# Splitting the row scatters around the first power and reordering the GNN stage of a fused GNN and expert kernel

## The edit

On GpSimd the eight scatters of a batch are given out in two groups of four, with the first power between them. On ScalarE the first two adjacency copies and the copy of the turned rows go ahead of the high half of the split, and the other two copies and the messages of tile 0 ahead of the copy of the turned halves. On VectorE the four gated products become a function of their own, which runs before the input variances and the low half; the het tile 0 moves out of the routing to a place behind the gated sum, with a wait that keeps it behind the previous batch's read of het. On TensorE the adjacency transposes 2 and 3 and the projection of tile 0 go ahead of the transposes of the halves, and the projection of tile 1 ahead of the logits.

```diff
@@ -436,13 +436,14 @@
                 pool.wait_ge(eps2, b + 1)
                 pool.tensor_tensor(rs2[:, p], pw2[:], mhalf[:, :, 0], ALU.pow).then_inc(rsq2, 1)
 
-            def scatter(half, par):
+            def scatter(half, par, first, last):
                 b, turn, p = back(half, par, 4)
-                pool.wait_ge(low_done, b + 1)
-                pool.wait_ge(high_done, b + 1)
-                pool.wait_ge(route, ROUTE * b + R_IDX)
-                pool.sem_inc(rows_go, 1)
-                for j in range(2 * T):
+                if first == 0:
+                    pool.wait_ge(low_done, b + 1)
+                    pool.wait_ge(high_done, b + 1)
+                    pool.wait_ge(route, ROUTE * b + R_IDX)
+                    pool.sem_inc(rows_go, 1)
+                for j in range(first, last):
                     pool.indirect_dma_start(rows, bass.IndirectOffsetOnAxis(ap=idx[:, p, j:j + 1], axis=0),
                                             xr[:, p, j % T].rearrange("p h d -> p (h d)"), None).then_inc(scattered[p], 16)
 
@@ -450,9 +451,11 @@
                 for par in range(2):
                     s0, s1, s2, s3, s4 = parts(back(half, par, 0)[0])
                     if s4:
-                        scatter(half, par)
+                        scatter(half, par, 0, T)
                     if s0:
                         rsqrt1(half, par)
+                    if s4:
+                        scatter(half, par, T, 2 * T)
                     if s2:
                         rsqrt2(half, par)
 
@@ -566,28 +569,27 @@
                         gap(half, par)
                     if s0:
                         degrees(half, par)
-                    if s3:
-                        high(half, par)
                     if s1:
                         adj_to_sbuf(half, par, 0)
                         adj_to_sbuf(half, par, 1)
                         xn_to_sbuf(half, par)
+                    if s3:
+                        high(half, par)
+                    if s1:
+                        adj_to_sbuf(half, par, 2)
+                        adj_to_sbuf(half, par, 3)
+                        messages(half, par, (0,))
                     if s3:
                         xc_to_sbuf(half, par)
                     if known(b) and b == NB + 2:
                         act.wait_ge(b1_out, 1)
                         act.wait_ge(adj_turned, T * NB)
                         shared_gelu(0, 0, True)
-                    if s1:
-                        adj_to_sbuf(half, par, 2)
                     if s2:
                         elu_floor(half, par)
-                    if s1:
-                        adj_to_sbuf(half, par, 3)
-                    if s2:
                         elu(half, par)
                     if s1:
-                        messages(half, par, (0, 1, 2, 3))
+                        messages(half, par, (1, 2, 3))
                     for n in cut_in(b):
                         cut_high(n)
                     if known(b) and b == 0:
@@ -691,22 +693,25 @@
             def het_tile(half, par, t):
                 b, turn, p = back(half, par, 1)
                 dve.wait_ge(th_done, T * b + t + 1)
-
+                if t == 0 and not (known(b) and b == 0):
+                    dve.wait_ge(mix, MIX * (b - 1) + MIX_OUT)
                 dve.scalar_tensor_tensor(out=het[:, t], in0=th[:, t], scalar=1.0, in1=ps[:, 3 + t % 2, D:2 * D],
                                          op0=ALU.subtract, op1=ALU.mult).then_inc(het_done, 1)
 
             def gate_of(half, par):
                 dve.tensor_scalar(gate[:], th[:], 0.5, 0.5, ALU.mult, ALU.add).then_inc(het_done, 1)
 
-            def combine(half, par):
+            def hom_gated(half, par):
                 b, turn, p = back(half, par, 2)
-                m = MIX * b
                 dve.wait_ge(het_done, HET * (b + 1))
                 dve.wait_ge(hom_done, b + 1)
                 for t in range(T):
                     dve.scalar_tensor_tensor(out=mix_o[:, t], in0=ps[:, 5, t * D:(t + 1) * D], scalar=rs1[:, p, t, 1:2],
                                              in1=gate[:, t], op0=ALU.mult, op1=ALU.mult).then_inc(mix, 1)
-                dve.wait_ge(mix, m + MIX_HOM)
+
+            def combine(half, par):
+                b, turn, p = back(half, par, 2)
+                dve.wait_ge(mix, MIX * b + MIX_HOM)
 
                 dve.scalar_tensor_tensor(out=mix_o[:], in0=het[:], scalar=-0.5, in1=mix_o[:], op0=ALU.mult, op1=ALU.add).then_inc(mix, 1)
 
@@ -779,8 +784,6 @@
                     one_hot(0, 4)
                 if s2:
                     elu_max(half, par)
-                if s1:
-                    het_tile(half, par, 0)
                 if s3:
                     dve.wait_ge(route, r + 5)
                     dve.scalar_tensor_tensor(out=r_l2[:], in0=hot[0], scalar=-BIG, in1=lg, op0=ALU.mult, op1=ALU.add).then_inc(route, 1)
@@ -956,12 +959,16 @@
                     if s0:
                         first_stats(half, par)
                         first_stats_ready(half, par)
+                    if s2:
+                        hom_gated(half, par)
+                    if s0:
+                        first_variances(half, par)
                     if s3:
                         low(half, par)
-                    if s0:
-                        first_variances(half, par)
                     if s2:
                         combine(half, par)
+                    if s1:
+                        het_tile(half, par, 0)
                     if known(b) and b == NB + 1:
                         count_out(0)
                     choose(half, par, s1, s2, s3)
@@ -1197,17 +1204,17 @@
                         homophily(half, par)
                     if s1:
                         turn_xn(half, par)
+                        turn_adj(half, par, 1, 2)
+                        turn_adj(half, par, 1, 3)
+                        project(half, par, (0,))
                     if s3:
                         turn_xc(half, par)
                     if s1:
-                        turn_adj(half, par, 1, 2)
-                        turn_adj(half, par, 1, 3)
+                        project(half, par, (1,))
                     if s3:
                         logits(half, par)
                     if known(b) and b == NB + 1:
                         count(0)
-                    if s1:
-                        project(half, par, (0, 1))
                     if s0:
                         turn_adj(half, par, 0, 0)
                     if s1:
```

## What the kernel has to compute

```python
def _L0_gnn_ref(x, adj, W_t, b_t, W_h, theta):
    norm = jnp.power(jnp.sum(adj, axis=-1) + 1e-06, -0.5)[..., None]
    f_hom = jnp.einsum('bnd,de->bne', x, theta) * norm
    f_hom = jnp.einsum('bnm,bmd->bnd', adj, f_hom) * norm
    f_het = jnp.einsum('bnd,de->bne', x, W_h)
    gate = jax.nn.sigmoid(jnp.einsum('bnd,de->bne', x, W_t) + b_t)
    return jax.nn.elu(gate * f_hom + (1.0 - gate) * f_het)
...
x = x + _L0_gnn_ref(_layernorm(x, axis=-1), adj, ...)
x = x + _L0_ffn_ref(_layernorm(x, axis=-1), ...)   # shared expert + top 2 of 8 experts
```

## Baseline

| what | value |
|---|---|
| median of 3 runs | 659.08 us (658.44 to 663.4) |
| span of the profiled execution | 656.1 us; no time of its own is recorded for it |
| TensorE busy | 536.0 us (82%) |
| VectorE busy | 518.0 us (79%) |
| ScalarE busy | 409.9 us (62%) |
| GpSimd busy | 346.5 us (53%) |
| row scatters (L446) | 128, 134.3 us busy |
| chain that ended last | GpSimd 35%, TensorE 32%, VectorE 13%, issue 13%, ScalarE 4%, DMA 2% |

### Profiler output for the unedited kernel

How to read it: one execution, slowest core, us unless ns; L and a number is a source line. 1 busy time by engine, 2 the same in 40 slices (tenths; PEclk the granted TensorE clock), 3 DMA queues, 4 the chain that set the end, 5 groups by cost and what they waited for, 6 DMA issues and landing times.

```text
span 656.1 us, 18661 instructions
## 1 busy us (share of the span) xinstructions
PE 536.0 (82%) x5043; PEld 416.9 (64%) x5044; DVE 518.0 (79%) x1509; ACT 409.9 (62%) x958; POOL 346.5 (53%) x353
## 2 busy tenths in 40 slices
PE   1877989898788876467999999999988999899640
PEld 1555556566566554146788888888877886666440
DVE  2478787788778788787799999999889997799433
ACT  2777666566666555475767677676655676888500
POOL 5123677777777777672000000000777777888874
PEclk9998898898998989669999999999989999999865
DMA  8574555555545535324233333333444543645322
GB/s 248 162 212 143 164 168 168 185 187 193 187 162 162 195 116 170 103 71 129 79 88 96 88 88 88 88 96 88 125 111 128 133 132 95 168 132 132 88 65 64
DMA packets 102755, 86.94 MB, mean 132 GB/s; under 512 B 11390, under 2 KB 82963, under 8 KB 102723
## 3 DMA queue, kind: packets, MB, share of 16 engines
q1 hardware_dynamic: 94242, 69.03, 35.0%
q0 software_dynamic: 8480, 17.53, 9.4%
HBM read 53.50 MB, written 28.18 MB: 124 GB/s over the span
## 4 chain that ended last, share of the span: by engine, by line
POOL 35%; PE 32%; DVE 13%; issue 13%; ACT 4%; DMA 2%; SPq 0%; POOLq 0%; DVEq 0%; ACTq 0%
POOL work L472 23%; POOL expert_rows L446 9%; PE ps L1307 6%; PE ps L1143 5%; PE ps L1291 4%; PE ps L1310 3%; PE ps L1293 3%; PE ps L1292 3%; POOL rs L430 2%; DVE work L653 2%; PE ps L1111 2%; PE ps L1280 2%; DVE work L663 1%; DMA bt_row<-in_L_gnn_b_t_dram 1%; DVE stats L676 1%
## 5 line engine op out<-in xcount | busy, mean ns | idle before, releaser
L472 POOL DMA_INDIRECT work<-expert_out,y_idx x128 | 151.3, 1182 | 196.9 <-DMA expert_out<-y_sb 158.2
L616 ACT ACTIVATE adj_sb<-ps,b 128x256 f32<-128x256 f32 x312 | 122.6, 475 | 77.0 <-PE ps L1293 63.3
L446 POOL DMA_INDIRECT expert_rows<-xr,idx x128 | 134.3, 1049 | 64.6 <-issue 35.6
L1307 PE MATMUL ps<-w,h_hi 128*128 x624 | 107.1, 273 | 6.6 <-DVE h_lo L1050 6.1
L1050 DVE TENSOR_TENSOR h_lo<-adj_sb,h_hi 128x1024 f16<-128x1024 f32 x78 | 95.6, 1225 | 2.7
L1291 PE MATMUL ps<-xb,w 128*128 128x256 f16 x312 | 85.9, 275 | 3.0 <-issue 1.4
L1310 PE MATMUL ps<-w,h_lo 128*128 x624 | 85.9, 219 | 0.0
L1293 PE MATMUL ps<-xb,w 128*128 128x256 f16 x312 | 85.6, 274 | 0.0
L1292 PE MATMUL ps<-xb,w 128*128 128x256 f16 x312 | 85.6, 274 | 0.0
L1247 PE MATMUL ps<-w,h_hi 128*128 128x128 f16 x256 | 49.9, 235 | 22.4 <-DVE h_lo L877 22.2
L1143 PE MATMUL ps<-w_gnn,work 128*128 128x384 f32 x128 | 65.5, 598 | 1.2 <-DVE work L695 1.2
(11 more groups left out here) (166 smaller groups left out, 1203.7 us busy)
## 6 DMA issues: line engine op xcount, KB each, us to landing
adj_sb<-in_adj_dram SPq DMA_DIRECT2D x16, 1024.0 KB, 5.8
rows_sb<-expert_rows SPq DMA_DIRECT2D x78, 128.0 KB
expert_out<-y_sb SPq DMA_DIRECT2D x78, 128.0 KB
work<-in_x_dram SPq DMA_DIRECT2D x32, 256.0 KB, 2.9
x_all<-work SPq DMA_DIRECT2D x16, 256.0 KB, 3.6
xn_t<-xc SPq DMA_DIRECT2D x16, 256.0 KB, 6.0
xcb<-xn_t SPq DMA_DIRECT2D x16, 256.0 KB, 3.2
out_dram<-x_all SPq DMA_DIRECT2D x16, 256.0 KB, 2.4
```

The source lines that it names most:

```text
L446: pool.indirect_dma_start(rows, bass.IndirectOffsetOnAxis(ap=idx[:, p, j:j + 1], axis=0), xr[:, p, j % T].rearrange("p h d -> p (h d)"), N ...
L472: pool.indirect_dma_start(yg[:, r, j], None, ys[g], bass.IndirectOffsetOnAxis(ap=y_idx[:, g, n:n + 1], axis=0)).then_inc(gathered[r], 16)
L616: last = act.activation(h_sb[:, q, c, 0:BLK], ps[:, 2 * q + c // 2, (c % 2) * BLK:(c % 2 + 1) * BLK], ACT.Gelu, bias=b1[:, bass.ds(e * FC ...
L1307: pe.matmul(ps[:, 4 + q, 2 * s * D:2 * (s + 1) * D], h_hi[:, q, c, s * P:(s + 1) * P], w, start=(c == 0 and s == 0), stop=False)
```

## Timing with the edit

Run time went up by 3.3%.

The changed kernel takes 682.00 us (681.19 to 682.73, 4 runs) against 658.76 us before: ratio 1.0334, 95% interval 1.0297 to 1.0371. It is 23.2 us slower.

What follows compares the result with a forecast made beforehand. The prediction took a new first-stage ring through homophily, copies, high half and mask, summed to 15.0 us a step, to bound the kernel; against 15.21 us, 0.2 us over about 13 steps saves 2 to 3 us, giving 657 us, range 647 to 668.

Steps and rivals of the forecast that it cites:

- GpSimd sets the pace before: First stage: GpSimd's chain through eight row scatters, first power and VectorE's address work sets the step, 15.21 us between powers.
- VectorE alone could step in 13.7 us: First stage: the power between the scatters removes VectorE's 1.49 us wait, so VectorE alone could step in about 13.7 us.
- The reordering closes a ring: First stage: ScalarE's high half waits behind copies that need homophily, which follows the mask; once around is 15.0 us.
- The ring takes 15.0 us: Mask to homophily, homophily 3.72, copies, high half to first top, top to mask and 0.1 hand-over: 15.0 us a step.
- The other terms: Ring without homophily: mask to homophily 0.59, copies 1.09 and 0.5, high half 4.10, top to mask 5.27 less 0.4.
- the gain of 0.2 us a step: First stage: the ring takes nearly all of GpSimd's gain, leaving some 0.2 us a step, 2 to 3 us in all.
- TensorE and ScalarE have room for what was moved: First stage: TensorE and ScalarE can take the moved work; no size was given.
- The way to the other side: First stage: a slower homophily would add time, to about 668 us; slower by over 1% had chance 0.25.

## Afterwards

### Why the prediction was wrong

The prediction was 657 us, no change; measured were 682.0 us, ratio 1.0334 (1.0297 to 1.0371).

**The main cause.** The reordering put the homophily matmuls on the loop that paces a step (31% of the chain of waits of the first stage, none before), and moved TensorE's idle stretch from behind homophily to just ahead of it; the granted clock drops to 1.2 GHz in that stretch, so homophily took 86.0 us where it took 63.1. Seven idle matmuls per step in the stretch brought homophily to 61.2 us and the kernel back to 659.94 us, a ratio to before of 1.0001 (0.9978 to 1.0025). That the 22.9 us of homophily come so near the 23.2 us that the kernel lost is partly chance, as the last paragraph of this part shows.

**GpSimd sets the pace before, and with the first power between the scatters VectorE alone could step in 13.7 us: right in direction.** With the scatters split and all else in the order of before, a step took 14.06 us against 15.05, and the kernel 645.63 us (ratio 0.9807); VectorE's waits for that power, 12.1 us in all, were gone. GpSimd did not leave the path, though: its scatters were still the largest line of the chain.

**The reordering closes a ring from the mask over homophily, the copies, the high half and the logits back to the mask: right.** ScalarE's wait for homophily grew from 0.2 to 45.2 us, and the chain of waits goes round that ring in 7 of 14 turns. With the reordering alone, without the split, the kernel took 683.79 us.

**The ring takes 15.0 us: this step failed, in one term.** Homophily was put in at 3.72 us, from one step that ran at full clock. After the change it took 86.0 / 16 = 5.38 us on average, and 6.62 in the turn of 17.54 us from 157.74 us on. The other terms held in that turn: 4.10 us from the high half to the first top (where choosing the experts begins) where 4.10 was put, 174.59 - 169.99 = 4.60 from there to the mask for 4.87, and 175.28 - 174.59 = 0.69 from the mask to homophily for 0.59. With 5.38 the same sum is 15.0 - 3.72 + 5.38 = 16.7 us; 16.43 were measured. (The step before was put at 15.2 us, from one pair of powers; its mean was 15.05, so the gain of 0.2 us a step was not there by the sum itself.) With the idle stretch filled, at full clock, the step took 14.79 us, near the 15.0, though the idle matmuls are then a part of it.

**"TensorE and ScalarE have room for what was moved": the mistake behind that term.** The room was counted, and not where it would lie. Moving two projections ahead of the logits left TensorE with nothing to do while VectorE chose the experts, 20.0 us in all ahead of the projection of tile 3, where it had waited 0.6 us. And what was moved is not free where it now stands: in six more of the 14 turns the chain goes over the moved adjacency transposes and the projection of tile 0. That a clock of 0.5 was at hand could be seen in the profile before, whose mean from 54 to 270 us was 0.90 (after it was 0.82): the homophily one step ahead of the one that gave 3.72 took 5.6 us.

**The way to the other side was named, as a slower homophily, to about 668 us.** The link is the right one, but what would slow it was not said, and the size was half of what came: 0.8 us a step was allowed for, and homophily grew from 63.1 / 16 = 3.94 to 5.38 us on average, and by 1.66 us over the 3.72 of the sum.

**What was lost against the kernel with only the scatters split** is 682.0 - 645.6 = 36.4 us. 22.1 of these came back with the idle stretch filled. The other 14.3 us are the longer ring at full clock and the idle matmuls' own place on it; the runs don't part these two. They nearly cancel with the 13.0 us that the split gains, and so the clock's part looks like the whole loss. What stays open too is an order that gives the other moves of the change without closing the ring; it wasn't tried.

### What to carry to other kernels

When work of TensorE is moved, ask where its idle stretch goes and what runs right behind it: a low-clock spell on the loop that paces the step adds its extra time to every step in which it falls, here in 13 of 14. What it costs off that loop was not measured. A duration that goes into a loop must be taken at both levels of the granted clock, and the likelier one chosen by what the engine does before it. Test a change of several moves one move at a time: here one of them alone made the kernel 1.9% faster, and the others made it 3.8% slower.

### What the runs showed of the hardware

Less matmul work made the kernel slower. With the scatters split and the engines in the order of before, leaving out half of homophily took the time from 645.63 to 659.26 us (ratios to before 0.9807 and 0.9983): in one step TensorE was empty for 3.5 of 4 us, the granted clock fell to 0.50 behind that, and the projections took 68.4 us in all instead of 59.1. In the changed kernel TensorE stood empty for 1.4 us, from 152.4 to 153.9 us; from 154 to 162 us the granted clock was 0.50, although TensorE was busy for 7.6 of these 8 us. And seven matmuls on zeros that nobody reads, put into that idle stretch, were followed by a clock of 1.00 over homophily.
